# A row broadcast by DMA in place of matmuls, and exact waits between the steps of a layer norm

## What was changed

In the tail of phase A the hash row `hrow` went to the 8 partitions of `h8` by four f32 matmuls with a row of ones and four VectorE copies out of PSUM. Now eight DMAs on SyncE's queue each copy the row to one partition, and each waits for the one before. In both layer norms `mul` and `fin` waited for the last instruction that VectorE had been given; now `mul` waits for the `sub` of its own chunk and `fin` for the `mul` of its own chunk.

```diff
@@ in emit_phase_a
-        self._tail_T_guards = (evK_s[NGL - 1], evV_v[NGL - 1])
@@ in tail_pieces
         def p_bcast():
             self.wait("Y", self.s_ve, ev["stat48"])
             self.dma("Y", self.hrow[0:1, :], self.stat48[0:16, :], self.s_sd)
-            sdv = self.s_sd.n
-            ks31, vv31 = self._tail_T_guards
-            self.wait("T", self.s_sd, sdv)
-            self.wait("T", self.s_sc, ks31)
-            self.wait("T", self.s_ve, vv31)
-            for q in range(4):
-                self.em("T", lambda t, q=q: t.matmul(
-                    ps[q][0:NEXP, :], self.onesrow_f[0:1, 0:NEXP],
-                    self.hrow[0:1, q * 512:(q + 1) * 512], start=True, stop=True))
-            mb = self.inc("T", self.s_mm, 1)
-            self.wait("V", self.s_mm, mb)
-            for q in range(4):
-                self.em("V", lambda v, q=q: v.tensor_copy(
-                    self.h8[:, q * 512:(q + 1) * 512], ps[q][0:NEXP, :]))
-            ev["h8"] = self.inc("V", self.s_ve, 1)
+            for e in range(NEXP):
+                self.wait("Y", self.s_sd, self.s_sd.n)
+                self.dma("Y", self.h8[e:e + 1, :], self.hrow[0:1, :], self.s_sd)
+            ev["sd"] = self.s_sd.n
 
         def p_wrow():
-            self.wait("V", self.s_ve, ev["h8"])
+            self.wait("V", self.s_sd, ev["sd"])
@@ in emit_ln
+            evSub = {}
+            evMul = {}
             for step, c in stages:
...
                     self.em("V", lambda v, x=xsl, lts=lts: v.tensor_sub(lts, x, ps[2][:]))
-                    self.inc("V", self.s_ve, 1)
+                    evSub[c] = self.inc("V", self.s_ve, 1)
                 elif step == "mul":
-                    self.wait("V", self.s_ve, self.s_ve.n)
+                    self.wait("V", self.s_ve, evSub[c])
                     self.em("V", lambda v, lts=lts: v.tensor_mul(lts, lts, ps[3][:]))
-                    self.inc("V", self.s_ve, 1)
+                    evMul[c] = self.inc("V", self.s_ve, 1)
                 else:
-                    self.wait("V", self.s_ve, self.s_ve.n)
+                    self.wait("V", self.s_ve, evMul[c])
```

## The program it belongs to

```python
xn = _layernorm(x, axis=-1)
x = x + _L0_attn_ref(xn, ...) + _L0_ffn_ref(xn, ...)

def _L0_attn_ref(x, ...):
    x = x + linear_attention(x, Wq, bq, Wk, bk, Wv, bv, Wo, bo)
    x = layer_norm(x, g1, beta1)
    y = jax.nn.relu(x @ W1 + b1) @ W2 + b2
    return layer_norm(x + y, g2, beta2)

def _L0_ffn_ref(x, W1, b1, W2, b2):
    h = jnp.mod(x_flat[:, :TOP_K].sum(axis=1).astype(jnp.int32), E)
    sel = jnp.stack([h, jnp.mod(h + 1, E)], axis=1)
    def step(acc, params):
        e, W1e, b1e, W2e, b2e = params
        w = jnp.any(sel == e, axis=1).astype(x.dtype) / TOP_K
        y = jnp.maximum(x_flat @ W1e + b1e, 0.0) @ W2e + b2e
        return (acc + w[:, None] * y, None)
```

## Baseline

| | us |
|---|---|
| median of 3 runs | 5572.84 |
| lowest and highest run | 5571.37, 5573.29 |
| profiled execution, its own time | 5572.6 |
| its span on the slowest core | 5571.1 |
| TensorE matmul busy | 4834.6 (87%) |
| VectorE busy | 1710.5 (31%) |
| ScalarE busy | 1154.4 (21%) |

### Its profile

How to read it: one execution, slowest core, us unless ns; L and a number is a source line. 1 busy time by engine, 2 the same in 40 slices (tenths; PEclk the granted TensorE clock), 3 DMA queues, 4 the chain that set the end, 5 groups by cost and what they waited for, 6 DMA issues and landing times.

```text
span 5571.1 us, 56564 instructions; the slowest of 8 cores (5563.2 to 5571.1 us)
## 1 busy us (share of the span) xinstructions
PE 4834.6 (87%) x21673; PEld 2132.1 (38%) x21673; DVE 1710.5 (31%) x3210; ACT 1154.4 (21%) x2204; POOL 352.8 (6%) x676
## 2 busy tenths in 40 slices
PE   4777599999999999999999999999999744469973
PEld 2333234444444444444444444444444211124422
DVE  3454322222222222222222222222222322422136
ACT  3444211111111111111111111111111111321221
POOL 1000000000000000000000000000000000000000
PEclk8777799999999999999999999999999856679975
DMA  3000022222222222222222222222221212012213
GB/s 58 31 31 31 14 36 38 36 37 40 39 35 38 38 35 38 38 36 37 38 38 37 38 38 35 38 38 37 36 39 30 34 38 46 12 25 40 37 21 121
DMA packets 105431, 209.45 MB, mean 38 GB/s; under 512 B 12832, under 2 KB 12976, under 8 KB 105168
## 3 DMA queue, kind: packets, MB, share of 16 engines
q0 software_dynamic: 93360, 172.23, 20.1%
q1 hardware_dynamic: 11808, 33.60, 1.8%
HBM read 361.06 MB, written 8.39 MB: 66 GB/s over the span
## 4 chain that ended last, share of the span: by engine, by line
PE 81%; DVE 7%; ACT 5%; issue 3%; DMA 3%; POOL 0%; DVEq 0%; ACTq 0%; SPq 0%; POOLq 0%
PE ps L785 32%; PE ps L823 32%; PE ps L1196 4%; PE ps L1217 4%; PE ps L481 3%; DMA xt_b<-xs 2%; PE ps L829 1%; PE ps L461 1%; PE ps L1016 1%; DVE ln_t L1148 1%; DVE acc L847 1%; DVE scol L417 1%; PE ps L995 1%; ACT xtm_a L439 1%; DMA xtm_b<-xs 1%
## 5 line engine op out<-in xcount | busy, mean ns | idle before, releaser
L785 PE MATMUL ps<-xnbf,w1s 128*128 128x512 bf16 x8192 | 1827.3, 382 | 53.7 <-DVE wb L770 32.4
L785 PEld LDWEIGHTS ps<-xnbf,w1s 128*128 128x128 bf16 x8192 | 799.8, 98 | 1047.9 <-issue 107.9
L823 PE MATMUL ps<-h_hi,w2s 128*128 128x512 bf16 x4096 | 923.5, 384 | 22.5 <-DVE acc L847 22.5
L823 PE MATMUL ps<-h_lo,w2s 128*128 128x512 bf16 x4096 | 904.9, 379 | 0.0
L847 DVE TENSOR_TENSOR acc<-acc,ps 128x512 f32<-128x512 f32 x992 | 615.4, 683 | 834.3 <-PE ps L823 532.5
L795 ACT ACTIVATE h_lo<-ps,eb_sb 128x512 bf16<-128x512 f32 x512 | 310.7, 690 | 1551.2 <-PE ps L785 1551.2
L795 ACT ACTIVATE h_hi<-ps,eb_sb 128x512 bf16<-128x512 f32 x512 | 310.7, 690 | 1460.9 <-PE ps L785 1460.9
L823 PEld LDWEIGHTS ps<-h_hi,w2s 128*128 128x128 bf16 x4096 | 404.8, 99 | 521.6 <-issue 51.4
L823 PEld LDWEIGHTS ps<-h_lo,w2s 128*128 128x128 bf16 x4096 | 400.9, 98 | 483.2
L803 DVE TENSOR_TENSOR h_lo<-h_lo,wb 128x512 bf16<-128x512 bf16 x512 | 183.4, 420 | 950.9 <-ACT h_lo L795 950.9
L803 DVE TENSOR_TENSOR h_hi<-h_hi,wb 128x512 bf16<-128x512 bf16 x512 | 183.3, 420 | 898.8 <-ACT h_hi L795 898.8
(11 more groups left out here) (186 smaller groups left out, 2301.2 us busy)
## 6 DMA issues: line engine op xcount, KB each, us to landing
w1s<-ew_pk POOLq DMA_DIRECT2D x256, 256.0 KB, 3.6
w2s<-ew_pk POOLq DMA_DIRECT2D x256, 256.0 KB, 3.6
xtm_a<-xs SPq DMA_DIRECT2D x32, 512.0 KB, 3.4
xt_b<-xs SPq DMA_DIRECT2D x32, 256.0 KB, 2.7
w1s<-w_pk POOLq DMA_DIRECT2D x32, 256.0 KB, 3.7
w2s<-w_pk POOLq DMA_DIRECT2D x32, 256.0 KB, 3.7
xtm_b<-xs POOLq DMA_DIRECT2D x16, 512.0 KB, 10.4
out<-otm_b SPq DMA_DIRECT2D x16, 512.0 KB, 9.0
```

The lines of the kernel that those rows point to most:

```text
L785: self.em("T", lambda t, k=k, tt=tt, slot=slot: t.matmul(ps[tt][:], self.w1t(slot, k), self.xnbf[:, k * TOWN + tt * 512:k * TOWN + (tt + 1 ...
L823: self.em("T", lambda t, j=j, tt=tt, slot=slot, hreg=hreg, lp=last_plain: t.matmul(ps[4 + tt][:], self.w2t(slot, j), hreg[:, j * TOWN + tt ...
```

## On the chip

About level: a run takes 0.30% less time than it did.

The changed kernel takes 5555.5 us (median of six executions, 5554.4 to 5557.3), a ratio of 0.9970 to the kernel before, with a 95% interval of 0.9958 to 0.9982: it is faster by about 17 us, or 0.3%. Executions in which the cores of a die ran at a lower clock are left out of every time given here. The prediction was 5557 us, range 5550 to 5566 us. The profiled execution took 5557.3 us.

The account below looks back on a forecast made before the run. The prediction put both changes on the chain that sets the end, with TensorE standing still around each and VectorE limiting the norms. Sum: 5572.8 + 5.7 (broadcast) - 21.3 (waits) = 5557.2 us, range 5550 to 5566 us.

Parts of the forecast that it names:

- Size of a freed wait: Both layer norms, VectorE: each of 14 freed waits per 512-token stretch saves 0.19 us, over eight stretches 21.3 us.
- That all of it reaches the end: Layer norms: VectorE is the limit and the last phase starts at the last apply, so all 21.3 us should count.
- Cost of the row copies: Broadcast: eight chained copies at 1.95 us, 15.6 us in place of 9.9 us, so 5.7 us lost.
- The rival that would have made it slower: Broadcast and norms: copies at 3.5 us lose 18 us, half of 21.3 us comes back; 5580 us, chance of slower 0.04.

## Review

### Why the prediction was right

The prediction was 5557 us and the kernel took 5555.5 us. The main cause of the result is the exact waits in the two layer norms, where a VectorE step waits for the step that made its input and no longer for the last one issued: with them alone the kernel took 5550.0 us, 22.8 us less than before, and the row copies alone made it 4.7 us slower (two executions). Both parts went the way that was forecast and the sizes were near; the three small errors below (0.6, 0.7 and 1.1 us) all made the forecast too long. They add up to 2.4 us and it missed by 1.7 us, so the near hit is not errors that cancelled.

- **Size of a freed wait: right.** The prediction read 0.19 us from the trace of before, as the difference between two starts with a wait on the instruction just before (0.79 us) and two where it saw none, `mul` to `sub` (0.60 us), and counted 14 such waits in each of 8 stretches, 21.3 us. In the kernel's code `sub` does wait, for the last step of the chunk two before, which has one instruction between: the kernel before already held the form that the change gave to `mul` and `fin`. After the change `sub` to `fin` is 0.60 us and `fin` to `mul` 0.46 us, as forecast, and the norms are 10.3 and 11.6 us shorter, 21.9 us in all. With only `fin` freed, 11.0 of it came (5.5 us in each norm), so the waits' costs are independent of each other. The trace of before also has a pair of steps with no wait between them, the first two of a norm's row computation (L1100, L1101); the third (L1104) waits for the second:

```profile
4783.48 0.68 DVE L1100 TENSOR_SCALAR ln_m<-ps 1x512 f32<-1x512 f32 x1 [11.58 <-PE ps L1090]
4784.09 0.67 DVE L1101 TENSOR_SCALAR ln_s<-ps 1x512 f32<-1x512 f32 x1
4784.86 0.68 DVE L1104 TENSOR_TENSOR ln_s<-ln_m 1x512 f32<-1x512 f32 x1
```

Without a wait it is 0.61 us from start to start, with one on the instruction just before 0.77 us. So a wait on an instruction one further back (0.60 us) costs nothing that can be seen here.

The Trainium skill's "VectorE: DVE Perf Modes" (The DRAIN you can't avoid) says that in a chain of copies "the semaphore costs nothing extra here", and its "Rules for kernel authors" advise to reduce the number of operations and not of semaphores. For the steps of this kernel the trace does not agree: with 128x512 f32, a wait on the instruction just before costs 0.19 us more than a wait on the one before that. No run here has the page's chain of copies.

- **That all of it reaches the end: right.** The prediction called VectorE the limit of the norms and had the phase behind start at the last `fin`. With the exact waits alone the norms gave 21.9 us and the kernel 22.8 us (interval 14 to 31 us); the feed-forward part kept its 463 us to within 1 us.
- **Cost of the row copies: right in kind, a little too large.** The prediction had 1.95 us for each link of the chain, from the 1.86 us of the gather and the 1.7 us of 4 KB row copies. It measured 1.83 us: 14.6 us instead of 15.6 us, so 4.7 us lost against the 9.9 us of the matmuls and PSUM copies, not 5.7 us. On the cores' median the stretch grew by 5.0 us, from 10.8 to 15.8 us. The Trainium skill's "DMA: Bandwidth & Descriptors" (Anatomy of one DMA — SWDGE (gpsimd) path) calls about 2.0 us of a DMA fixed, and most of it completion; that is said of DMAs that GpSimd issues, and these are issued by SyncE. The runs agree with the kind: 8 KB landed in 1.75 us where 4 KB took 1.7 us, and eight copies without the chain were done in 6.6 us instead of 14.6 us.
- **Not in the sum: 1.1 us back after the barrier.** From the barrier to the first expert matmul it was 7.7 us before and 6.6 us after, and 6.6 to 6.7 us in both other kernels with row copies, against 7.5 to 8.1 us in the two with matmuls. The stretch begins with VectorE's memset at the barrier. Timeline of the kernel before and, behind the dots, after:

```profile
652.03 0.06 DVE L298 MEMSET dum<- 128x2 f32 x1
652.64 0.51 POOL L292 DMA_DIRECT2D eb2cur<-eb_rows  x1 [632.40 <-DVE dum L298]
652.71 4.01 SPq L292 DMA_DIRECT2D wtmp<-wrow_bf  x2
...
656.34 0.06 DVE L298 MEMSET dum<- 128x2 f32 x1
656.58 2.23 SPq L292 DMA_DIRECT2D wtmp<-wrow_bf  x2
656.95 0.51 POOL L292 DMA_DIRECT2D eb2cur<-eb_rows  x1 [636.70 <-DVE dum L298]
```

SyncE issues the first weight row 0.24 us after the memset starts, not 0.68 us, and ahead of GpSimd's DMA instead of behind it. That row then lands in 1.65 to 1.67 us on every core, against 1.9 to 3.4 us before. The earlier issue is 0.44 us, the faster landing most of the rest. Why SyncE is sooner, and the landing faster, was not tested.

- **The rival that would have made it slower** had each copy at the slowest landing in the trace (3.4 us) and half of the norms' gain missing. That slowest landing is the first weight row behind the barrier, shown above, issued 0.07 us after one DMA of GpSimd's and shortly before its next ones. In the quiet stretch where the eight copies stand none took over 1.9 us on any core. A row copy can be that slow: the second weight row, issued while GpSimd's loads were in flight, took 4.3 to 5.8 us in the changed kernel. That those loads are the cause was not tested.

### What to carry to other kernels

In a VectorE stream with interleaved chains, wait for the event of the producer, not for the last instruction issued: find the cost in the trace as the difference of start-to-start times of a pair with a wait and a pair without (0.79 against 0.60 us here), and multiply by the number of pairs with another instruction between producer and consumer. The product counts in full where VectorE sets the pace, as in these norms. Small DMAs that don't depend on each other should share one wait at the end: eight chained copies cost 14.6 us, eight free ones 6.6 us, and the matmul broadcast that lay between them (9.9 us) was worth replacing only in the second form: with the exact waits in place the kernel took 5550.0 us with matmuls, 5555.5 us with the chain and 5544.3 us (one execution) without it. Test the parts of a change alone; here one gave 22.8 us and the other took 4.7 us back.

### What the runs showed of the hardware that was not expected

Single VectorE starts come 0.35 us late, at the same instructions on all eight cores. Before, two `fin` to add pairs of layer norm 2 stand at 1.00 us instead of 0.65 us; this is one:

```profile
5416.26 0.55 DVE L1162 TENSOR_SCALAR ln_t<-ln_t,g_sb,be_sb 128x512 f32<-128x512 f32 x1
5417.26 0.69 DVE L1167 TENSOR_TENSOR acc<-acc,ln_t 128x512 f32<-128x512 f32 x1 [0.46 <-DVE ln_t L1162]
```

After the change they are gone from layer norm 2, and two such delays stand in the row computation of layer norm 1 (1.14 us instead of 0.79 us). That is why layer norm 1 gained 10.3 us and layer norm 2 11.6 us in the whole change, while with the exact waits alone, where the delays stayed in layer norm 2, the gains were 11.0 and 10.9 us. The place goes with the form of the broadcast: all three kernels with row copies have the delays in layer norm 1, all three with matmuls have them in layer norm 2, whatever the waits in the norms are. With the row copies alone layer norm 1 was therefore 0.7 us longer and layer norm 2 0.7 us shorter. What they are is open; no run was made for them.
